# Conditioned tokens made transposed by TensorE, row order for the gathers made by VectorE, router work by four tiles

### Which function is being tuned?

```python
def cond(x, slot, W, b, lora_As, lora_Bs):              # x [32, 32, 512], W [512, 512], rank 16
    A, B = lora_As[slot], lora_Bs[slot]                 # one pair for each of the 32 sequences
    return x @ W.T + b + ((x @ A) @ B) * 2.0

def ffn(x, ...):                                        # xt [1024, 512], 16 experts, inner size 128
    xt = x.reshape(-1, 512)
    scores = softmax(xt @ router_w + router_b) + router_bias
    # top 2 of the 4 groups by their best score, then the top 2 experts within these groups
    gate = scores at the two chosen experts, 0 elsewhere
    y = sum over e of gate[:, e] * ((silu(xt @ w1[e] + b1[e]) * (xt @ w2[e] + b2[e])) @ w3[e] + b3[e])
    z = (silu(xt @ sw1 + sb1) * (xt @ sw2 + sb2)) @ sw3 + sb3        # shared, inner size 256
    return y + z

out = x + ffn(cond(x, ...), ...)
```

### What was edited?

TensorE makes the conditioned tokens with their 512 dimensions on partitions (weights as the stationary operand, 512 tokens moving), for one half of the tokens at a time, in four banks. ScalarE adds the bias while it copies them out of PSUM, once whole and once as the high part. The transposes of the conditioned tiles on TensorE go; VectorE turns the copies in 32x32 blocks, four instructions for each half, and four DMAs for each half store them to DRAM with the dimensions in another order, which a second layout of the experts' first weights follows. The low-rank product runs 256 tokens at a time over all 128 rows. Logits are made for four tiles into four column groups and turned back with one transpose; softmax and choice go by four tiles. The copy of x and of the weights is loaded by chunks of 128 dimensions, and the zero fill of the result rows is issued after the last low-rank gather has landed. The core of the diff:

```diff
--- before.py
+++ after.py
...
+            load_xT(0, 0)
             sp.dma_start(slot_i[:], seq_slot).then_inc(seq_in, 16)
...
-            load_xT(3)
-            sp.wait_ge(condW_done, KC)
+            sp.wait_ge(xT_in[KC - 1], 16)
+            for k in range(KC):
...
-            for i in range(TILES):
-                sp.wait_ge(xt_ready, i + 1)
-                sp.dma_start(xt_rows[i * P:(i + 1) * P, :], xt_place(i)).then_inc(xt_stored[i % XT_RING], 16)
-            sp.wait_ge(cond_done, TILES)
+            sp.dma_start(b3s_raw[:], b3s).then_inc(b3s_in, 16)
+
+            by_quarter = xt_rows.rearrange("(n b t) (q c) -> n q t b c", n=HALVES_T, t=COLS, q=QUARTER)
+            for n in range(HALVES_T):
+                sp.wait_ge(xt_ready, KC * (n + 1))
+                for q in range(QUARTER):
+                    sp.dma_start(by_quarter[n, q], xt_turned[n][q * COLS:(q + 1) * COLS]).then_inc(xt_stored[n], 16)
+            sp.wait_ge(cond_done, HALVES_T * KC)
...
+            def whole_xtT(n, m):
+                act.wait_ge(cond_done, n * KC + m + 1)
+                act.activation(xtT_whole[n][:, m, :], cond_bank(n, m)[:], ACT.Identity, bias=condb_sb[:, m:m + 1]
+                               ).then_inc(xt_whole, 1)
+
+            def hi_xtT(n, m):
+                act.activation(xtT_split[n][0][:, m, :], cond_bank(n, m)[:], ACT.Identity, bias=condb_sb[:, m:m + 1]
+                               ).then_inc(xtT_hi, 1)
...
-            for s in range(2, XT_RING):
-                act.wait_ge(xt_stored[s], 16 * TILES // XT_RING)
+            copy_loraA(1)
+            hi_lhT(1)
+            act.wait_ge(small_in, 16 * 6)
+            for m in range(KC):
+                whole_xtT(0, m)
+                hi_xtT(0, m)
+            act.wait_ge(zeros_set, 1)
+            act.wait_ge(lora_in[3], 16)
+            for k in range(K):
+                act.dma_start(y_rows[k * T:(k + 1) * T, :].rearrange("(i p) d -> p i d", p=P),
+                              zeros[:].unsqueeze(1).to_broadcast([P, TILES, DIM])).then_inc(rows_zeroed, 16)
+            hi_loraB(2)
+            copy_loraA(2)
+            hi_sw12(0)
+            hi_lhT(2)
+            hi_loraB(3)
+            copy_lgT(0)
+            copy_loraA(3)
+            exps(0)
+            hi_lhT(3)
+            hi_sw12(1)
+            for m in range(KC):
+                whole_xtT(1, m)
+            for m in range(KC):
+                hi_xtT(1, m)
+            copy_lgT(1)
+            exps(1)
...
-            def add_cond(i):
-                dve.wait_ge(cond_done, i + 1)
-                if i >= XT_RING:
-                    dve.wait_ge(xt_stored[i % XT_RING], 16 * (i // XT_RING))
-                dve.tensor_tensor(xt_place(i), cond_bank(i)[:], condb_sb[:], ALU.add).then_inc(xt_ready, 1)
...
+            def lo_xtT(n, m):
+                dve.wait_ge(xtT_hi, n * KC + m + 1)
+                rest(xtT_split[n][1][:, m], xtT_whole[n][:, m], xtT_split[n][0][:, m], xtT_done)
+
+            def turn_xt(n, m):
+                dve.wait_ge(xt_whole, n * KC + m + 1)
+                dve.transpose(xt_turned[n][:, :, m * COLS:(m + 1) * COLS], xtT_whole[n][:, m, :]).then_inc(xt_ready, 1)
+
...
+            def shift_logits(n):
+                tiles = slice(n * BATCH, (n + 1) * BATCH)
+                dve.wait_ge(logits_done, n + 1)
+                then(dve.tensor_reduce(red[:, tiles], lg, AX.X, ALU.max))
+                dve.tensor_tensor(lgs[:, tiles], lg, over_experts(red[:, tiles], BATCH), ALU.subtract).then_inc(shifted, 1)
...
+            shift_logits(0)
+            mask_lh(3)
+            choose(0)
+            lo_sw12(1)
+            dve.wait_ge(lgT_done, 1)
+            for m in range(KC):
+                turn_xt(1, m)
 
...
-            choose(PAIRS - 2)
-            shift_logits(PAIRS - 1)
-            choose(PAIRS - 1)
-            lo_xtT(TILES - 1)
+            shift_logits(1)
+            choose(1)
+            for m in range(KC):
+                lo_xtT(1, m)
             hidden(0)
...
+            def cond_first(k):
+                w_hi, w_lo = (part[:, k, :] for part in condW_split)
+                x_hi, x_lo = (part[:, k, :] for part in xT_split[0])
+
+                def over_dims(w, x, start):
+                    for m in range(KC):
+                        pe.matmul(cond_bank(0, m)[:], w[:, m * P:(m + 1) * P], x, start=start, stop=False)
+
+                pe.wait_ge(condW_hi, k + 1)
+                pe.wait_ge(xT_hi, k + 1)
+                over_dims(w_hi, x_hi, k == 0)
+                pe.wait_ge(condW_done, k + 1)
+                over_dims(w_lo, x_hi, False)
+                pe.wait_ge(xT_done, k + 1)
+                over_dims(w_hi, x_lo, False)
+
+            def cond_second(m, first, last):
+                if m >= 1 and first == 0:
+                    pe.wait_ge(xtT_hi, m)
                 for k in range(first, last):
-                    if i == 0:
-                        pe.wait_ge(condW_done, k + 1)
-                    product(cond_bank(i)[:], xT_tile(k, i), [part[:, k, :] for part in condW_split],
-                            start=(k == 0), stop=False)
+                    pe.wait_ge(xT_done, KC + k // 2 + 1)
+                    product(cond_bank(1, m)[:], [part[:, k, m * P:(m + 1) * P] for part in condW_split],
+                            [part[:, k, :] for part in xT_split[1]], start=(k == 0), stop=False)
 
             def turn_lora(g):
...
-            def cond_lora(g):
-
-                pe.wait_ge(lhT_done, g + 1)
-                pe.wait_ge(loraB_done, g + 1)
-                for n, (p, q) in enumerate(((0, 0), (0, 1), (1, 0))):
-                    for i in range(2 * g, 2 * g + 2):
-                        rows = slice(i % 2 * P // 2, (i % 2 + 1) * P // 2)
-                        mm = pe.matmul(cond_bank(i)[:], lhT_split[p][rows, 0:P], loraB_split[q][rows, g % 2, :],
-                                       start=False, stop=(n == 2))
-                        if n == 2:
-                            mm.then_inc(cond_done, 1)
-
-            def turn_xt(i):
-                pe.wait_ge(xt_ready, i + 1)
-                if i >= 2:
-                    pe.wait_ge(xt_whole, i - 1)
+            def cond_lora(n):
+
+                for m in range(KC):
+                    for g in range(2 * n, 2 * n + 2):
+                        pe.wait_ge(lhT_done, g + 1)
+                        pe.wait_ge(loraB_done, g + 1)
+                        at = g % 2 * GT
+                        for p, q in ((0, 0), (0, 1), (1, 0)):
+                            mm = pe.matmul(cond_bank(n, m)[:, at:at + GT], loraB_split[q][:, g % 2, m * P:(m + 1) * P],
+                                           lhT_split[p][:, g % 2, :], start=False, stop=(p == 1 and g % 2 == 1))
+                    mm.then_inc(cond_done, 1)
+
+            def logits_turned(n):
+                pe.wait_ge(xt_whole, KC * (n + 1))
+                pe.wait_ge(small_in, 16 * 6)
+                if n >= 1:
+                    pe.wait_ge(shifted, n)
                 for k in range(KC):
-                    mm = pe.transpose(bank[2 + i % 2][:, k * P:(k + 1) * P], xt_place(i)[:, k * P:(k + 1) * P], ident[:])
-                mm.then_inc(xt_turned, 1)
-
-            def logits_turned(q):
-                pe.wait_ge(xt_whole, 2 * q + 2)
-                if q >= 1:
-                    pe.wait_ge(shifted, q)
-                for i in range(2):
-                    for k in range(KC):
-                        mm = pe.matmul(bank[6][k * COLS:(k + 1) * COLS, i * P:(i + 1) * P],
-                                       rw_split[:, k].rearrange("p m e -> p (m e)").bitcast(F32), xtT_whole[i][:, k, :],
-                                       start=True, stop=True)
+                    for c in range(BATCH):
+                        mm = pe.matmul(bank[7][c * COLS:(c + 1) * COLS, 0:P], rw_sb[:, k, :],
+                                       xtT_whole[n][:, k, c * P:(c + 1) * P], start=(k == 0), stop=(k == KC - 1))
                 mm.then_inc(lgT_done, 1)
 
-            def logits(q):
-
-                if q == 0:
-                    pe.wait_ge(both_ready, 1)
-                pe.wait_ge(lgT_copied, q + 1)
-                for i in range(2 * q, 2 * q + 2):
-                    mm = pe.matmul(bank[6][:, 2 * P + i * E:2 * P + (i + 1) * E], lgT[:, (i % 2) * P:(i % 2 + 1) * P],
-                                   both[:], start=True, stop=True)
-                mm.then_inc(logits_done, 1)
+            def logits(n):
+                pe.wait_ge(lgT_copied, n + 1)
+                pe.transpose(bank[7][:, P:2 * P], lgT[:], ident[:]).then_inc(logits_done, 1)
...
-                    cond_w(i + 2, KC // 2, KC)
-                if i == TILES - 2:
-                    pe.wait_ge(sw12_done, 2)
-                if i >= TILES - 2:
-
-                    shared_up(0, (0,), (i - TILES + 2) * KC // 2, (i - TILES + 3) * KC // 2)
-                if i % 2 == 0 and i >= 2:
-                    logits_turned((i - 2) // 2)
```

(139 more changed lines are left out.)

343 lines of the change are left out of this document (109 added, 234 removed).

### What did one profiled run look like?

The page is one execution under the profiler, slowest core; times in us unless marked ns, Lnnn a source line. Parts: engine busy times, 40 slices in busy tenths (PEclk is TensorE's granted clock), DMA queues, the critical chain, the costliest instruction groups (busy, mean ns, idle before and its releaser), DMA issues.

```text
span 134.6 us, 2304 instructions
## 1 busy us (share of the span) xinstructions
PE 128.7 (96%) x837; PEld 102.0 (76%) x837; DVE 89.5 (66%) x217; ACT 49.3 (37%) x89; POOL 21.0 (16%) x36
## 2 busy tenths in 40 slices
PE   6899999999989999999999999999999999999992
PEld 6667667687566587788878888988688888888891
DVE  1857565526498996889999945545644269997731
ACT  3571365183683464621953455433021210000000
POOL 7746202000000000100018200004550000000000
PEclk9999999999999999999999999999999999999999
DMA  3999999999940089507404999402233999522322
GB/s 107 323 317 330 370 394 302 410 402 387 379 158 27 27 215 333 211 5 285 183 0 96 285 315 372 186 1 78 83 139 77 385 364 396 193 85 86 120 111 78
DMA packets 13788, 28.99 MB, mean 215 GB/s; under 512 B 1904, under 2 KB 2160, under 8 KB 13648
## 3 DMA queue, kind: packets, MB, share of 16 engines
q1 hardware_dynamic: 8752, 17.56, 37.3%
q10 hardware_dynamic: 3808, 7.08, 14.0%
q0 software_dynamic: 1216, 4.20, 9.7%
HBM read 19.40 MB, written 9.44 MB: 214 GB/s over the span
## 4 chain that ended last, share of the span: by engine, by line
PE 76%; DMA 8%; DVE 8%; ACT 4%; issue 2%; DVEq 0%
PE bank L1028 56%; DMA lora_raw<-in_lora,lora_row 6%; PE bank L1259 5%; PE bank L1273 3%; PE bank L1095 2%; DMA slot_i<-in_seq_slot 2%; PE bank L1105 2%; DVE xt_ring L731 1%; PE bank L1336 1%; PE bank L1253 1%; PE bank L1114 1%; PE bank L1072 1%; DVE xT_l L700 1%; DVE sw_l L700 1%; PE bank L1084 1%
## 5 line engine op out<-in xcount | busy, mean ns | idle before, releaser
L1028 PE MATMUL bank<-xtT_h,sw_h 128*128 128x512 f32 x32 | 13.1, 410 | 0.0
L1028 PE MATMUL bank<-xtT_h,w12e_h 128*128 128x512 f32 x32 | 13.1, 409 | 0.0
L1028 PE MATMUL bank<-condW_h,xT_h 128*128 128x512 f32 x29 | 12.5, 432 | 0.5 <-DVE condW_l L700 0.5
L1028 PE MATMUL bank<-xtT_h,sw_l 128*128 128x512 f32 x32 | 12.5, 392 | 0.0
L1028 PE MATMUL bank<-xtT_h,w12e_l 128*128 128x512 f32 x32 | 12.5, 391 | 0.0
L1028 PE MATMUL bank<-xtT_l,sw_h 128*128 128x512 f32 x32 | 12.5, 390 | 0.0
L1028 PE MATMUL bank<-xtT_l,w12e_h 128*128 128x512 f32 x32 | 12.5, 390 | 0.0
L1001 DVE SCALAR_TENSOR_TENSOR x_sb<-rows_sb,val,x_sb 128x512 f32<-128x512 f32 x16 | 11.7, 747 | 0.2
L1028 PE MATMUL bank<-condW_l,xT_h 128*128 128x512 f32 x29 | 11.4, 392 | 0.0
L1028 PE MATMUL bank<-condW_h,xT_l 128*128 128x512 f32 x29 | 11.3, 391 | 0.0
L1007 DVE TENSOR_TENSOR x_sb<-x_sb,bank 128x512 f32<-128x512 f32 (+1 forms) x9 | 5.6, 626 | 4.7 <-PE bank L1028 4.7
(11 more groups left out here) (200 smaller groups left out, 282.4 us busy)
## 6 DMA issues: line engine op xcount, KB each, us to landing
y_rows<-zeros ACTq DMA_DIRECT2D x2, 2048.0 KB, 12.2
rows_sb<-y_rows SPq DMA_DIRECT2D x8, 512.0 KB, 7.3
xt_rows<-xt_ring SPq DMA_DIRECT2D x8, 256.0 KB, 4.5
x_sb<-in_x SPq DMA_DIRECT2D x1, 2048.0 KB, 9.6
w_ring<-in_w SPq DMA_DIRECT2D x4, 512.0 KB, 9.3
out<-x_sb ACTq DMA_DIRECT2D x7, 256.0 KB, 2.1
xT_raw<-in_xT SPq DMA_DIRECT2D x3, 512.0 KB, 6.5
sw_raw<-in_sw SPq DMA_DIRECT2D x1, 1024.0 KB, 6.4
```

The lines of the kernel that those rows point to most:

```text
L1028: mm = pe.matmul(out, a[p], b[q], start=(start and n == 0), stop=(stop and n == 2))
```

### How fast was the old version?

| | before |
|---|---|
| time, median of 3 runs | 137.07 us (136.75 to 137.29) |
| the profiled execution | 136.36 us, its span 134.6 us |
| TensorE busy | 128.7 us, 96% of the span |
| VectorE busy | 89.5 us, 66% |
| ScalarE busy | 49.3 us, 37% |
| TensorE's share of the chain that ended last | 76% (DMA 8%, VectorE 8%, ScalarE 4%) |
| granted TensorE clock, mean of the span | 1.0 of full speed |

### Faster or slower?

The kernel now needs 4.4% less time.

| | before | after |
|---|---|---|
| median | 136.99 us (136.75 to 137.29, 4 runs) | 130.89 us (130.57 to 131.28, 4 runs) |
| ratio | | 0.9555, 95% interval 0.9519 to 0.9591 |
| the profiled execution | 136.36 us, span 134.6 | 131.28 us, span 129.5 |
| TensorE busy | 128.7 us | 123.5 us |
| VectorE busy | 89.5 us | 86.0 us |

The kernel is 6.1 us faster.

The account below looks back on a forecast made before the run. TensorE was taken to bound the kernel, so removed work shows nearly in full: 7.8 us less 2.7 for the low-rank product less 1.5 of new waiting, about 3.6 us gained, giving 133.4 us, between 130.8 and 137.2.

Parts of the forecast that it names:

- Transposes on TensorE gone: Conditioning stage on TensorE: the transposes of eight tiles go, at 0.59 us for four, saving about 4.7 us.
- Logits by four tiles: Small products turning the logits, 0.62 us for each of four pairs, about 2.5 us, give way to two transposes, 0.3 us.
- Low-rank product with 256 columns: 24 matmuls taking 3.6 us become 48 of 256 columns taking 5.4 to 7.2 us: 1.8 to 3.6 us more.
- Waits for the biased copies gone: Conditioning stage: most of TensorE's waits for the biased copies go, as copies no longer separate a tile's products, 0.9 us.
- New waiting: TensorE reaches the counting earlier, VectorE has 2 us more: 1 to 2 us waiting there or for the four-tile choice.
- VectorE's transposes: Four stand before the second choice; at 2 us each TensorE would run dry some 6 us before the counting, for 139.5 us.
- The main products: TensorE's main products keep their number and width; no gain or loss was counted for them.

### Why the prediction had the right mechanism and came out 2.5 us too high

The prediction was 133.4 us (130.8 to 137.2), a gain of 3.6 us, from the claim that TensorE's queue bounds the kernel and that work taken out of it ahead of the counting shows nearly in full. The kernel took 130.89 us, 6.1 us less than before. The main cause of that is the one it named: TensorE has less to do before it counts the experts. Counting begins at 51.85 us, not at 57.06, and the 77.5 us behind it did not change. With 32 idle transposes put back on TensorE the new kernel took 134.64 us in eight groups and 134.24 us in one block, 3.75 and 3.35 us more, so that part alone carries more than half of the 6.1 us. For the other 2.4 to 2.8 us there is the account of the traces, and no run that takes a part of it away.

Term by term:

- Transposes on TensorE gone, 4.7 us forecast. It was priced with a piece of 0.59 us for four that follows small products on 32 columns of the array. Four behind ordinary products take 0.44 us. Start to start all of them took 3.7 us, and put back they took 3.5 us in the traces. Mis-sized by about 1 us.
- Logits by four tiles, 2.2 us forecast (2.5 less 0.3). The traces give 1.6 us: 0.62 us was a dear one of the four old pieces, and the last of them took 0.35. No run isolates it.
- Low-rank product with 256 columns, forecast to cost 1.8 to 3.6 us more. It costs 2.2 us more: 48 matmuls of 0.12 us each, 5.9 us against 3.7, because the old ones ran as pairs of 64 rows side by side. With two thirds of it left out the kernel took 129.80 us, 1.1 us less, not the 3.8 us that 32 matmuls take: of the second half's share 1.8 us went into a wait that grew from 1.2 to 3.0 us, and of the first half's 0.7 us into a new one for ScalarE's copies.
- Waits for the biased copies gone, 0.9 us forecast. They went, and with them 0.5 us for the masked product and 0.7 us for loads and split weights. A new wait of 1.1 us came for a copy of the low-rank factors. Its length belongs to the execution as much as to the kernel: where the same code ran up to it in other kernels it was 0 to 1.0 us.
- New waiting, 1.5 us forecast, at the counting, at the position tables or for the choice of four tiles. The size was near and the reasoning was not. TensorE does wait 1.2 us, but ahead of the shared expert's products, for the low part of the shared weights, which stands on VectorE behind the first choice of four tiles. At the tables, where the reasoning placed the trouble, there is no wait. VectorE's 2 us of added work were about right: the slack fell from 2.1 to 0.1 us. The step that failed is that TensorE would also come earlier to tables that stand still. VectorE's work on them starts from TensorE's last logits and moved with it: the tables were ready at 63.2 us, not at 66.3. With the 32 transposes put back the counting came 3 us later, and the slack was 0.1 us all the same (ready at 66.2 us, used at 66.3).
- VectorE's transposes, feared as the way to a slower kernel at 2 us each, took 0.69 us, the length of the adds that they replace. The Trainium skill ("Vector Engine (DVE) Microarchitecture Reference", section 3.8) says that the block transpose sustains one element per cycle and lane; the trace agrees in that the transpose costs no more than plain work of that size: 512 columns took 0.691 us there and 0.667 us in a subtraction.
- The main products, priced at no change because they keep their number and width. This is the largest miss: the 132 split products of 512 columns took 1.7 us less, start to start. A product next to another kind takes 0.31 to 0.34 us to the next start and not 0.23. The old order had 27 of them behind its opening stretch and the new one 14, which is 1.1 us. The other 0.6 us lie in the opening stretch and are not firm: the first 36 products took 8.3 to 9.0 us in kernels that are the same up to there. That the neighbours are the cause is read from two traces, and no run varies them alone. For plain transposes it was tried, and there the price comes back in the transposes themselves.
- Not in the forecast either: the turning of the low-rank factors and the first low-rank step took 0.8 us less. 0.5 of it is no work: twice four transposes stood ahead of a wait and count to their end (0.66 us) and not to the next start (0.41).

The forecast of 3.6 us was thus too low by what the products and the low-rank steps next to them took less (2.5 us), by the low-rank product (0.5 us) and by the waits (0.4 us: they were to grow by 1.5 less 0.9, and grew by 0.2), and too high by the transposes (1.0), the logits (0.6) and a longer warm-up (0.3). In the two profiled executions that makes 5.1 us; the last 1.0 us between 5.1 and 6.1 is how these two lie to the medians of their kernels. That the total came within 2.5 us owes something to luck, as misses of 3.4 us on one side and 1.9 us on the other met.

Two rivals were tested. The zero fill of the result rows, which the change also puts off, has no part in the gain: issued 4.1 us earlier, at 22.3 us, the kernel took 130.84 us. And the kernel can't be read by TensorE's queue alone any more. With the 1.2 us wait for the shared weights taken away, by making their low part ahead of the choice, the kernel took 130.73 us, no less, because the dense experts' weights then took 6.7 us to land in the median, not 4.7, and TensorE waited 1.2 us for what follows them. With the load of x issued behind these weights as well they landed in 3.8 us, the wait was gone, and the kernel took 129.68 us. So the change used up not only the slack at the tables but nearly all in the load of the dense weights: 0.4 us is left there. One rival stands untested: the change also loads x and the weights by chunks of 128 dimensions, and no run puts the old order of loads back. It would bear first on the opening stretch, in which the products took 0.6 us less.

### What carries over to other kernels?

Where one engine is 96% busy, count what it is given to do, start to start and by kind of neighbour, and expect its waits to move and not to vanish: here every wait named in the forecast went and its length came back elsewhere. Before forecasting that another engine's result becomes the limit, look at what starts that engine's work: here it was TensorE itself, so both moved together. A saving on the bounding engine also brings forward the requests of everything behind it, so find the second chain (here a 1 MB load issued behind a 2 MB one that nobody needs until the end) before forecasting the next gain. An operation without a row was priced well here by one with the same number of elements for each lane.

### What did the runs show of the hardware?

- A float32r matmul of 128x128 on 256 columns came every 0.119 us in a run of 24, one on 512 columns about every 0.23 us among its like (twelve in 2.75 us), but 0.31 to 0.34 us behind another kind and 0.32 us ahead of a group on 32 or 64 rows or columns of the array. Pairs of 64 rows on 512 columns came at 0.15 us for each of the two.
- Four float32 transposes of 128x128 took 0.44 us in the chain behind split products and 0.59 us behind products of 32-column groups. A block of 32 took 3.49 us, and so did eight groups of four between split products.
- In the kernel with two thirds of the low-rank product left out, TensorE stood still for 3.0 us, and the granted clock fell from 1.00 to 0.54 in the stretch in which it began again and was 0.50, the 1.2 GHz level, for the 4 us after. Its mean over the span was 0.974 there and in one more of the five executions, and 0.998 or 0.999 in the other three, so the same work does not always lose it. In the new kernel a wait of 1.2 us at the same place left the clock at 1.00. The Trainium skill ("TensorE: Matmul & The Clock Gate", Part 1) says that a gate passes half or all of the pulses of a 2.4 GHz clock, depending on how busy the array has lately been; the trace agrees, with 0.50 as the low level. The twelve products behind the long wait took 5.4 us, against 2.9 us for the same twelve in the new kernel at full clock, so the lower level cost about 2.5 us there beyond the wait itself.
